# Group norm and attention: projection parts, evacuations and output work dealt out over other steps of a pair

**Trace summary.** The page is one execution under the profiler, slowest core; times in us unless marked ns, Lnnn a source line. Parts: engine busy times, 40 slices in busy tenths (PEclk is TensorE's granted clock), DMA queues, the critical chain, the costliest instruction groups (busy, mean ns, idle before and its releaser), DMA issues.

```text
span 3640.8 us, 102219 instructions
## 1 busy us (share of the span) xinstructions
PE 3510.6 (96%) x41808; PEld 2175.1 (60%) x41808; DVE 2456.7 (67%) x4436; ACT 2733.8 (75%) x4933; POOL 2506.8 (69%) x2108
## 2 busy tenths in 40 slices
PE   3899999999999999999999999999999999999998
PEld 2465665665666666666666666666666666666664
DVE  7776666766667676666666667676666667666664
ACT  4687777777777777777777777777777777777774
POOL 4476776676777776776777777767777677677675
PEclk7999999999999999999999999999999999999999
DMA  3122223223232232223223232232223223222221
GB/s 107 34 64 50 77 58 78 65 64 84 52 77 72 59 77 65 71 65 77 65 65 83 54 77 70 60 77 63 73 66 74 68 63 82 58 59 61 58 60 53
DMA packets 294356, 244.71 MB, mean 67 GB/s; under 512 B 169216, under 2 KB 267520, under 8 KB 293888
## 3 DMA queue, kind: packets, MB, share of 16 engines
q1 hardware_dynamic: 293888, 238.17, 26.0%
HBM read 69.74 MB, written 33.55 MB: 28 GB/s over the span
## 4 chain that ended last, share of the span: by engine, by line
PE 86%; DVE 6%; ACT 3%; issue 2%; POOL 2%; SPq 0%; DMA 0%; POOLq 0%; DVEq 0%; ACTq 0%
PE G L393 18%; PE S L438 11%; PE M L418 11%; PE S L439 10%; PE G L408 9%; PE G L472 9%; PE O L459 6%; PE O L457 6%; PE O L461 6%; DVE mx L849 2%; ACT phi L722 1%; ACT p L722 1%; POOL plo L1167 1%; DVE xh L821 1%; ACT qk L635 1%
## 5 line engine op out<-in xcount | busy, mean ns | idle before, releaser
L1167 POOL TENSOR_TENSOR plo<-p,phi 128x512 f16<-128x512 f32 x2048 | 2448.5, 1210 | 1044.3 <-ACT p L722 1037.2
L849 DVE TENSOR_REDUCE mx<-M 128x1 f32<-128x512 f32 x2048 | 1405.0, 689 | 1050.0 <-PE M L418 1043.4
L722 ACT ACTIVATE phi<-S 128x512 f16<-128x512 f32 x2048 | 1231.3, 601 | 717.0 <-PE S L439 685.5
L722 ACT ACTIVATE p<-S 128x512 f32<-128x512 f32 x2048 | 1228.8, 600 | 0.0
L457 PE MATMUL O<-vb,phi 128*128 128x65 f16 x8192 | 963.1, 193 | 12.8 <-POOL plo L1167 12.6
L459 PE MATMUL O<-vb,phi 128*128 128x64 f16 x8192 | 967.9, 195 | 0.0
L461 PE MATMUL O<-vb,plo 128*128 128x65 f16 x8192 | 960.3, 192 | 0.0
L457 PEld LDWEIGHTS O<-vb,phi 128*128 128x128 f16 x8192 | 773.9, 97 | 264.4 <-POOL plo L1167 24.2
L459 PEld LDWEIGHTS O<-vb,phi 128*128 128x128 f16 x8192 | 766.2, 97 | 238.7 <-issue 1.2
L438 PE MATMUL S<-qk 128*128 128x512 f16 x2048 | 778.8, 380 | 17.9 <-ACT p L722 17.6
L393 PE MATMUL G<-xh,wT 128*128 128x512 f16 x3072 | 778.2, 380 | 10.5 <-DVE xh L821 5.4
(11 more groups left out here) (102 smaller groups left out, 1865.2 us busy)
## 6 DMA issues: line engine op xcount, KB each, us to landing
qk<-qkhi SPq DMA_DIRECT2D x1024, 64.0 KB, 2.0
xin<-in_x_dram SPq DMA_DIRECT2D x64, 512.0 KB, 3.6
qk<-qklo SPq DMA_DIRECT2D x512, 64.0 KB, 2.0
yb<-in_x_dram SPq DMA_DIRECT2D x60, 512.0 KB, 4.3
out_dram<-yb SPq DMA_DIRECT2D x60, 512.0 KB, 2.9
qk<-mxs SPq DMA_DIRECT2D x256, 2.0 KB
oT<-in_L_conv_w_qkv_dram SPq DMA_DIRECT2D x12, 256.0 KB, 5.0
oT<-onh SPq DMA_TRANSPOSE x128, 3.2
```

Source lines behind the costliest of these rows:

```text
L722: e = nc.scalar.activation(dst[:, s % RING, :], S[s % 2][:, :], ACT.Exp, bias=math.log(P_UNIT), scale=float(D) ** -0.5 / QK_UNIT ** 2)
L849: nc.vector.reduce_max(mx2[:, i % NT, i // NT:i // NT + 1], M[i % 2][:, :], AX.X).then_inc(reduced, 1)
L1167: nc.gpsimd.tensor_tensor(plo[:, s % RING, :], p32[:, s % RING, :], phi[:, s % RING, :], ALU.subtract).then_inc(plo_done, 1)
```

**Timings so far.**

- time, median of 3 runs: 3642.45 us (3642.35 to 3643.03)
- the profiled execution's own time, its span: 3642.53 us, 3640.8 us
- TensorE (PE) busy: 3510.6 us, 96%
- ScalarE (ACT) busy: 2733.8 us, 75%
- GpSimd (POOL) busy: 2506.8 us, 69%
- VectorE (DVE) busy: 2456.7 us, 67%
- mean granted TensorE clock: 0.989
- exponentials phi and p, one of each a step: 601 and 600 ns
- subtraction plo, one a step: 1210 ns
- maximum mx of a tile: 689 ns
- scores, maxima and projection matmuls of 512 columns, as recorded: 379 to 381 ns
- matmuls of the values, as recorded: 192 to 195 ns

**Reference program.**

```python
x_norm = group_norm32(x, gamma, beta)          # 32 groups, eps 1e-6
qkv = einsum('oc,bchw->bohw', w_qkv, x_norm) + b_qkv
q, k, v = split(qkv, 3, axis=1)                # 8 heads, d = 64, n = 1024
attn = softmax(einsum('bhdn,bhdm->bhnm', q, k) * d ** -0.5, axis=-1)
out = einsum('bhnm,bhdm->bhdn', attn, v).reshape(b, c, h, w)
return x + einsum('oc,bchw->bohw', w_proj, out) + b_proj
```

**Patch.** The tables of steps change; a pair does the same work. In step 0 the projection part stands ahead of the values and not behind them. The low part of v starts at element 72 of its row and not at 65, and a row has 136 elements and not 129. Evacuations of a group are named by tables of their own. The diff, cut to its core:

```diff
-        VW = 2 * D + 1
+        VLO = D + 8
+        VW = VLO + D
...
-        EVEN_AT = (*range(11, 21), *range(20, 26))
+        EVEN_AT = (*range(11, 19), 20, 21, 21, 22, 23, 23, 24, 25)
...
+        OUTPUTS_AT = (1, 9, 18, 25)
...
-        QK_STEPS = ((0, 1, 2), (4, 5, 5), (7, 8, 9), (11, 12, 13))
-        ON_HI_AT, ON_LO_AT, OT_AT = 3, (4, 6), 7
-        Y_STEPS = ((10, 20, 21), (25, 26, 27))
-        Y_END_AT = (23, 28)
-        V_STEPS = (16, 16, 17, 17, 18, 18, 19, 19, 23, 23, 24, 24, 28, 28, 29, 29)
-        V_END_AT = ((21, 22), (31, 31))
-        RES_AT = 7
+        QK_STEPS = ((0, 1, 2), (4, 5, 6), (8, 9, 10), (12, 13, 14))
+        QK_HI_AT, QK_LO_AT = (4, 8, 12, 16), (5, 11, 14, 17)
+        ON_HI_AT, ON_LO_AT, OT_AT = 3, (6, 7), 8
+        Y_STEPS = ((3, 7, 11), (15, 21, 29))
+        Y_END_AT = (13, 31)
+        V_STEPS = (16, 16, 17, 18, 18, 19, 20, 20, 24, 24, 25, 26, 26, 27, 28, 28)
+        V_END_AT = (22, 30)
+        RES_AT = 4
...
-        X_HI_AT = ((0, 24), (1, 13), (1, 24), (2, 13))
-        X_LO_AT = (((0, 29), (0, 30)), ((1, 14), (1, 15)), ((1, 29), (1, 30)), ((2, 14), (2, 15)))
-        STATS_AT = ((2, 19), (2, 21), (3, 2), (3, 4))
-        CHANNEL_AT, MEAN_AT = (3, 6), (3, 28)
-        RSTD_AT = ((0, 2), (0, 3), (0, 4), (0, 6), (0, 13))
+        X_HI_AT = ((0, 24), (1, 10), (1, 24), (2, 10))
+        X_LO_AT = (((0, 28), (0, 29)), ((1, 15), (1, 16)), ((1, 28), (1, 29)), ((2, 15), (2, 16)))
+        STATS_AT = ((2, 19), (2, 24), (3, 2), (3, 8))
+        CHANNEL_AT, MEAN_AT = (3, 12), (3, 28)
+        RSTD_AT = ((0, 2), (0, 3), (0, 8), (0, 12), (0, 15))
...
-                            if has_next and t - 2 == QK_STEPS[group][-1]:
+                            if has_next and t == QK_HI_AT[group]:
                                 evac_qk(at, p + 1, group, G[0])
...
-                            if has_next and t - 3 == QK_STEPS[group][-1]:
+                            if has_next and t == QK_LO_AT[group]:
                                 split_qk_lo(at, p + 1, group)
...
-                    nc.tensor.matmul(o[:, 0:D], hi, vb[:, par, mt, hd, D + 1:VW],
+                    nc.tensor.matmul(o[:, 0:D], hi, vb[:, par, mt, hd, VLO:VW],
...
+                        if t == 0 and has_next:
+                            queries_keys(at, b, p, t)
                         if s > 0 or not first:
                             values(at, s - 1)
...
+                        if t > 0 and has_next:
+                            queries_keys(at, b, p, t)
...
-                        if s % NT == 1 and (s > 1 or not first):
-                            outputs(at, (s // NT - 1) // 2, (s // NT - 1) % 2)
+                        if t in OUTPUTS_AT and (s > 1 or not first):
+                            n = PSTEPS // NT * p + OUTPUTS_AT.index(t) - 1
+                            outputs(at, n // 2, n % 2)
```

More of the change, by code:

```diff
@@ L195, in wait @@
             eng.wait_ge(semaphore, count)
-        EVEN_AT = (*range(11, 21), *range(20, 26))
+        EVEN_AT = (*range(11, 19), 20, 21, 21, 22, 23, 23, 24, 25)
         MX_CAST_AT = 10
         MX_COPY_AT = 11
-        QK_STEPS = ((0, 1, 2), (4, 5, 5), (7, 8, 9), (11, 12, 13))
-        ON_HI_AT, ON_LO_AT, OT_AT = 3, (4, 6), 7
-        Y_STEPS = ((10, 20, 21), (25, 26, 27))
-        Y_END_AT = (23, 28)
-        V_STEPS = (16, 16, 17, 17, 18, 18, 19, 19, 23, 23, 24, 24, 28, 28, 29, 29)
-        V_END_AT = ((21, 22), (31, 31))
-        RES_AT = 7
-        XS_AT = ((0, 19), (1, 2), (1, 19), (2, 2))
-        X_HI_AT = ((0, 24), (1, 13), (1, 24), (2, 13))
-        X_LO_AT = (((0, 29), (0, 30)), ((1, 14), (1, 15)), ((1, 29), (1, 30)), ((2, 14), (2, 15)))
-        STATS_AT = ((2, 19), (2, 21), (3, 2), (3, 4))
-        CHANNEL_AT, MEAN_AT = (3, 6), (3, 28)
-        RSTD_AT = ((0, 2), (0, 3), (0, 4), (0, 6), (0, 13))
-        FIRST_STATS_AT = ((0, 2), (0, 3), (0, 4), (0, 6))
-        FIRST_CHANNEL_AT, FIRST_MEAN_AT = (0, 7), (0, 12)
+        OUTPUTS_AT = (1, 9, 18, 25)
[7 more added lines that the diff above has]
+        RES_AT = 4
+        XS_AT = ((0, 19), (1, 2), (1, 19), (2, 2))
+        X_HI_AT = ((0, 24), (1, 10), (1, 24), (2, 10))
[3 more added lines that the diff above has]
+        RSTD_AT = ((0, 2), (0, 3), (0, 8), (0, 12), (0, 15))
+        FIRST_STATS_AT = ((0, 2), (0, 3), (0, 6), (0, 7))
+        FIRST_CHANNEL_AT, FIRST_MEAN_AT = (0, 8), (0, 12)
         FIRST_RSTD_AT = ((0, 15),) * 5
-        LAST_RES_AT = ((3, 13), (3, 14), (3, 19), (3, 20))
+        LAST_RES_AT = ((3, 12), (3, 13), (3, 15), (3, 16))
         def max_tiles_at(p, t):
@@ L353, in batch @@
                             load_residual(b - 1, p, yb[:, p % 2, :])
-                        if t == Y_END_AT[1] + 1 and not first:
+                        if t == Y_END_AT[1] and not first:
                             store(b - 1, p, yb[:, p % 2, :])
@@ L397, in project_qk, with queries_keys @@
                     mm.then_inc(qk_mm, 1)
+            def queries_keys(at, b, p, t):
+                for group, part in ((g, i) for g in range(4) for i in range(3) if QK_STEPS[g][i] == t):
+                    if part == 0:
+                        wait(pe, qk_evac, at(4 * PAIRS, 4 * (p + 1) + group))
+                        if group == 0:
+                            wait(pe, v_ready, at(2 * PAIRS, 2 * p + 2))
+                    if group == 0 and p == PAIRS - 1:
+                        wait(pe, xh_ready, at(2 * CT, 2 * CT + 2 * part + 4))
+                    project_qk(at, p + 1, group, part, G[0], xpar=(b + (p + 1) // PAIRS) % 2)
             def project_v(at, pair, part, bank, parts=2, xpar=0):
@@ L577, in batch @@
                                 wait(pe, y_evac, 2 * CT * (b - 1) + 2 * p + 1)
-                            elif part == 1 and i == 0:
+                            elif part == 2 and i == 0:
                                 wait(pe, ot_placed, OT_PLACED * PAIRS * b)
@@ L731, in batch @@
                         for i in range(2):
-                            if has_next and t == V_END_AT[i][0]:
+                            if has_next and t == V_END_AT[i]:
                                 evac_v(at, p + 1, i, G[0])
@@ L834, in split_v @@
                 src = bank[:, :].rearrange("p (m d) -> p m d", d=D)
-                nc.vector.scalar_tensor_tensor(out=v[:, :, D + 1:VW], in0=src, scalar=V_UNIT, in1=v[:, :, 0:D],
+                nc.vector.scalar_tensor_tensor(out=v[:, :, VLO:VW], in0=src, scalar=V_UNIT, in1=v[:, :, 0:D],
                                                op0=ALU.mult, op1=ALU.subtract).then_inc(v_ready, 1)
@@ L1049, in batch @@
                         for i in range(2):
-                            if has_next and t == V_END_AT[i][1]:
+                            if has_next and t == V_END_AT[i]:
                                 split_v(at, p + 1, i, G[0])
```

**After the run.** Change in run time: -0.53%.

The changed kernel takes 3623.29 us (median of 5 runs, 3620.35 to 3626.02) and the kernel before 3642.45 us (3642.24 to 3643.29): 0.9947 of the time, 95% interval 0.9932 to 0.9961. That is 19.2 us less; 32 us were forecast. Of the 17 runs of the kernel before that stand beside the first four experiments, one was slow (8022 us); the 16 fast ones have a median of 3642.9 us, and those experiments are compared with it.

A forecast was written before the change was run, and what follows sets the result against it. TensorE was taken to bound the kernel; 0.5 us of waiting back in each of 64 pairs gives 32 us, alignment, start and end nothing: 3642 - 32 = 3610 us, between 3586 and 3636 us.

The forecast's parts named there:

- TensorE bounds the kernel and no matmul goes away: Steady stretch: TensorE busy 891.57 of 900 us; matmuls only move, needing 53.1 of 54.8 us a pair.
- 0.5 us a pair comes back, 32 us in all: Over 64 pairs, TensorE gets back 0.5 us of waiting each, 32 us in all.
- every bare step: Steps 3, 6, 14, 15, 22, 30, 31: 1.01 us, shorter than two exponentials (1.20 us), so TensorE waits; four are left.
- The alignment gives nothing: Value matmuls: 31 ns each for about 65 columns whatever tile of v they read, so aligning v gives nothing.
- Start and end stay: Start and end of the kernel: no change in time.
- The strongest way to the other side: Steps 21 to 24: VectorE and ScalarE late, TensorE waits 0.3 us more a pair than saved, 3662 us; slower: chance 0.10.
- the earlier v split: Before step 0: the v split comes a step earlier, before step 0 needs it; no separate size given.

The follow-up runs named there:

- the first four experiments: Kernel before with v alignment alone, 3635.3 us; changed kernel without alignment, 3631.8; with last maximum tile in step 24, 3619.53; with GpSimd's subtraction short in three steps, 3599.7.
- one variant: The changed kernel with the last maximum tile of the pair's second table in step 24, not 25: 3619.53 us, ratio 0.9939 to the kernel before.

**Why the prediction was right in direction and too large in size.**

**The main cause of the result.** The changed kernel is 19.2 us faster (3642.45 to 3623.29 us), from two sources that the forecast did not count on. Moving the low part of v to a multiple of 16 bytes gives 8 us: alone, it took the kernel from 3642.9 to 3635.3 us. The step tables give 11 us (alone 3631.8 us), all of it in the first image, whose pairs have no output projection and went from 54.4 to 50.9 us. In images 2 to 15 the tables by themselves gave nothing, 54.80 us a pair against 54.79. There TensorE hardly waits in steps 0 and 15 any more, which saves 0.7 us a pair, and waits elsewhere, 0.38 us of it more in step 26, for the cast of the row maxima. That the time fell between the forecast's bounds of 3586 and 3636 us is luck in this sense: the gain that was forecast for every pair was, net, not there, and two gains that were put at nothing or not looked at stood in for it.

**TensorE bounds the kernel and no matmul goes away: right.** Usual distances sum to 53.07 us a pair in both kernels, where 53.1 had been estimated. The forecast set this against the 54.8 us that a pair took and called the difference at most 1.5 us of waiting; it is 1.7 us, and by the starts 1.0 us of it were waits and 0.7 us short excesses. The recorded idle time of 0.5 us a pair was half of the waits.

**0.5 us a pair comes back, 32 us in all: the step that failed.** The count took every bare step (scores, maximum and values only) as a place of waiting, and fewer bare steps as less waiting, with no working from them to the 0.5 us. In images 2 to 15 the bare steps 3, 6, 14, 22, 30 and 31 had no waits before (0.00 us a pair each); the waits lay in step 15, the second of two bare ones in a row (0.43 us), and in step 0 (0.36 us). One reason is that the forecast set a bare step of 1.01 us against recorded durations, 1.20 us for two exponentials. Back to back they overlap in the record:

```profile
212.05 0.59 ACT L722 ACTIVATE p<-S 128x512 f32<-128x512 f32 x1
212.57 0.60 ACT L722 ACTIVATE phi<-S 128x512 f16<-128x512 f32 x1
213.07 0.59 ACT L722 ACTIVATE p<-S 128x512 f32<-128x512 f32 x1
```

Two exponentials take 1.02 us from start to start here, as long as a bare step, and GpSimd's subtractions follow each other after 1.11 to 1.16 us, so a single bare step puts them behind by little. The wait of step 15 went as the mechanism says: dealing out the parts did end the waits for the exponentials, from 16.2 us recorded from the second image on to 0.7 us, the first image included. That of step 0 went by two other causes, told below.

What was not counted is the chain that ends in step 26: last maximum matmul, reduction, combination, two casts, transpose. TensorE has 0.19 us less work to cover it (two v parts for one output part), and the first cast grew from 205 to 547 ns because it now meets GpSimd's subtraction: each of the 66 long ones ended 25 to 31 ns after the end of a GpSimd instruction. With that subtraction cut to 32 columns in steps 25 to 27, the cast takes 172 ns and the kernel 3599.7 us; with the last maximum tile moved to step 24 and one set of statistics out of step 24, it takes 3600.9 us. Either takes away 22 to 24 us. With step 26 freed, the tables would thus bring about 11 + 22 = 33 us, near the 32 us of the forecast, though 14 us of them lie in the first image; this is a sum of two runs and no run of its own.

The Trainium skill has the rule, in "SBUF — State Buffer", section "SBUF: two separate sides": VectorE and GpSimd share a pair of ports, which the one that starts first holds for its whole instruction while the other is blocked, where VectorE runs in a two-port mode or has two inputs in SBUF. The traces agree: a cast of 0.17 us that begins during a subtraction ends with that subtraction, after 0.92 us in one variant, and takes 0.17 us again when GpSimd is idle. In which mode it ran they do not show.

**The alignment gives nothing: wrong.** The forecast divided 0.37 us by 12 matmuls and took the 31 ns for the same everywhere. One by one the starts say otherwise. Before, a value matmul on the low part of v was followed by the next after 34 ns where that part began off a multiple of 16 bytes, in 14 tiles of 16, and after 29 ns in the two tiles where it began on one. The average hid 5 ns in every third matmul. All of it would be 4 x 5 x 0.875 x 32 = 0.56 us a pair; 0.13 us came, because with aligned rows another excess appears, 6 to 7 ns after the 2nd and the 7th matmul of a run of twelve and after the one behind the run. The Trainium skill, in "SBUF — State Buffer", section "Door 1: The DMA port swizzle", says that SBUF has lines of 16 bytes and that each crossing to a new line costs. By that, 64 columns of float16 (128 bytes) touch 8 lines from a multiple of 16 bytes on and 9 from elsewhere, and the latter were the slower. But 65 columns touch 9 lines at any address and were followed after 29 ns, so crossings alone do not account for the 5 ns, and no run here shows the mechanism.

**Start and end stay: nearly.** The first step starts at the same time in both (118.4 us), and the tail behind the last step is 1.5 us longer. But the first image is no part of the start, and it was not looked at. Before, its step 26 took 3.50 us in every pair, with no output part in steps 25 and 26 to cover the same cast chain, where the casts took 0.70 and 1.07 us beside GpSimd; the wait in it was 2.32 us and is 0.47 us now. That alone is 4 x 1.85 = 7.4 of its 14 us; most of the rest is in steps 17 to 19 and 27 to 28, which had waits of 1.9 us a pair together and now have 0.3 (4 x 1.6 = 6.4 us). This split is read from the two traces; no run made one of these changes alone.

VectorE and GpSimd before, first image, step 26:

```profile
218.60 0.70 DVE L857 TENSOR_SCALAR mxp<-nmx 128x8 f16<-128x8 f32 x1
219.33 1.07 DVE L859 SCALAR_TENSOR_TENSOR mxp<-nmx,mxp 128x8 f16<-128x8 f32 x1
...
218.12 2.27 POOL L1167 TENSOR_TENSOR plo<-p,phi 128x512 f16<-128x512 f32 x2 [0.19 <-ACT p L722]
```

**The strongest way to the other side** was VectorE late after two maxima in each of steps 21 and 23, beside work moved to steps 22 and 24, at 0.3 us a pair. It came in part. The second maximum matmul of step 23 waits 0.12 us in every pair for the reduction of the tile two before it, which stands behind the v split (`vb`) of step 22:

```profile
1290.90 0.68 DVE L843 SCALAR_TENSOR_TENSOR vb<-G,vb 128x512 f16<-128x512 f32 x1
1291.50 1.88 DVE L857 TENSOR_REDUCE mx<-M 128x1 f32<-128x512 f32 x3
...
1292.08 0.20 PE L477 MATMUL O<-vb,plo 128*128 128x65 f16 x1
1292.24 0.39 PE L434 MATMUL M<-qk 128*128 128x512 f16 x1
```

The larger wait, 0.38 us more in step 26, is VectorE's too, but of another kind: with only the last maximum tile moved into step 24 it went away in three pairs of four, though VectorE had no less to do.

**The lead of step 0.** The forecast put the end of the wait in step 0 down to the earlier v split. For the second and third pair of an image the traces bear that out: 2.21 us before, 1.87 us now. In the first pair it is the lead, the projection part put ahead of the values (2.66 us before, mostly 2.26 us now, 2.8 to 3.3 us with the new tables and without the lead): with the projection behind the values again the kernel took 3633.85 us, 10.6 us more than with it, since GpSimd waits there for the next image's variance and delivers the low part late.

**Left open:** why the 2nd, the 7th and the 13th matmul of a run are followed 6 to 7 ns late once v is aligned, and how much of the wait of step 26 each of its two conditions would leave alone; no run gave TensorE its old work back in front of the transpose. That step 15 no longer waits because an output part now stands in it is read from the traces alone.

**What to carry to other kernels.**

When work is dealt out evenly over steps to end the waits of the busiest engine, list the short serial chains that run beside it (here reduction, casts, transpose) and check that enough work still stands in front of the instruction that ends each. A tiny VectorE instruction on SBUF can last as long as the GpSimd instruction that it meets, so time it at its new place and not at its old one. Read the start-to-start distance of short matmuls by the address they read, not on average, and look at the images that lack a part of the work by themselves.

**What the hardware showed that was not expected.**

- VectorE beside GpSimd. Between the two kernels, with the same shapes and only the steps changed, the bias on the residual went from 749 to 1505 ns a piece, the low part of x from 861 to 1126 ns, that of the outputs from 695 to 860 ns. VectorE's busy time rose by 134 us (2456.7 to 2590.2 us) with not one instruction more, so its busy share is in part waiting: the 88 long ones among the low parts of x each ended 545 to 551 ns after the end of a subtraction that ran when they began. Rows of the kernel after:

```profile
L829 DVE TENSOR_TENSOR xh<-xs,xh 128x512 f16<-128x512 f32 x128 | 143.7, 1126 | 0.0
L850 DVE TENSOR_TENSOR onh<-on,onh 128x512 f16<-128x512 f32 x128 | 109.9, 860 | 1.1 <-ACT onh L658 1.1
...
L894 DVE TENSOR_SCALAR yb<-yb,bias 128x1024 f32<-128x1024 f32 x60 | 90.3, 1505 | 0.2 <-DMA yb<-in_x_dram 0.2
...
L865 DVE TENSOR_SCALAR mxp<-nmx 128x8 f16<-128x8 f32 x128 | 47.1, 368 | 4.4
```

- A matmul of 64 columns that reads from a multiple of 16 bytes is followed after 28 to 29 ns (in the aligned kernels 34 ns after the 2nd of a run), from elsewhere after 33 to 35 ns; its neighbours of 65 columns, at any address, after 29 ns.
- In the aligned kernels a run of value matmuls has an excess of 6 to 7 ns in most steps at its 2nd, 7th and 13th instruction, whichever kind stands there, a 512-column projection included (222 ns and not 215). It is in the kernel with the alignment alone too, as short excesses of 0.57 us a pair.
